# The order of the shift, the first attention products, turned z and the sum in a fused adaLN block

### What does this kernel compute?

```python
h = layernorm(x) * (1 + ca) + sa                 # x: 32 sequences x 256 tokens x 128
K = exp(h @ Wk1.T + bk1)
S = cumsum(K * h) / (cumsum(K) + 1e-6)
Q = sigmoid(h @ Wq1.T + bq1)
O_ar = S * Q
E = [0, h[1:] - O_ar[:-1]]
K2 = sigmoid(0.02 / sqrt(D) * (shifted(h) @ Wk2.T + bk2))
O_ma = cumsum(K2 * E) * shifted(q_activation(Q))
x = x + ga * ((O_ar + O_ma) @ Wproj.T + bproj)
h = layernorm(x) * (1 + cb) + sb
e = argmax(h @ centroids.T)
y = relu(expert_norm_e(h) @ W1[e] + b1[e]) @ W2[e] + b2[e]
x = x + gb * (h + y)
```

### What was edited?

On TensorE, the shift and the products with Oar of chunk c go ahead of the transposes of turned z of chunk c-3 (the first work of the round, directly behind the previous round's transposes of x). The shift now opens the accumulation in ps_proj. The residual goes behind turned z's transposes. On ScalarE, the copy of the sum goes ahead of turned x in every round, where before only the last round had it there.

```diff
             for c in range(-3, NC):
                 a, n, q, z = c + 3, c + 2, c + 1, c - 3
-                if in_a(z):
-                    turn_z(z)
                 if in_a(c):
+
                     wait(pe, s_x1, c)
                     if c == 0:
                         pe.wait_ge(s_mod, 4)
                         pe.wait_ge(s_shift, 16)
-                    pe.matmul(ps_proj[:, :], ident[:, :], x_in[:, c % XR, :, :].rearrange("p t d -> p (t d)"),
-                              start=True, stop=False)
                     pe.matmul(ps_proj[:, :].rearrange("p (s t d) -> p s t d", s=CS, t=L // P), ones_bf[0:3, :],
                               shift_in[:, CS * c:CS * c + CS, :].unsqueeze(2).to_broadcast([3, CS, L // P, D]),
-                              start=False, stop=False)
-                if in_a(z):
-                    logits(z)
-                    turn_back(z)
-                if in_a(c):
+                              start=True, stop=False)
                     pe.wait_ge(s_Oar, c + 1)
                     pe.wait_ge(s_wg, c + 1)
                     for t in range(CN):
                         s, l = t * P // L, t * P % L
                         pe.matmul(ps_proj[:, t * P:(t + 1) * P], Oar[:, c % 2, s, l:l + P], wg[:, CS * c + s, :],
                                   start=False, stop=False)
+                if in_a(z):
+                    turn_z(z)
+                if in_a(c):
+                    pe.matmul(ps_proj[:, :], ident[:, :], x_in[:, c % XR, :, :].rearrange("p t d -> p (t d)"),
+                              start=False, stop=False)
+                if in_a(z):
+                    logits(z)
+                    turn_back(z)
...
@@ ScalarE @@
             for c in range(-2, NC):
                 n, q, z, y, o = c + 2, c + 1, c - 3, c - 2, c - 1
                 i = c + 4
-                if c == NC - 1:
+                if in_a(o):
                     sum_of(o)
                 if in_a(n) and n != 1:
                     turned_x(n)
...
-                if in_a(o) and c < NC - 1:
-                    sum_of(o)
                 if in_a(z - 1):
 
                     rows_of(z - 1)
```

### What did one profiled run look like?

How to read it: one execution, slowest core, us unless ns; L and a number is a source line. 1 busy time by engine, 2 the same in 40 slices (tenths; PEclk the granted TensorE clock), 3 DMA queues, 4 the chain that set the end, 5 groups by cost and what they waited for, 6 DMA issues and landing times.

```text
span 326.3 us, 7874 instructions
## 1 busy us (share of the span) xinstructions
PE 288.3 (88%) x1909; PEld 232.5 (71%) x1909; DVE 252.9 (77%) x653; ACT 244.7 (75%) x538; POOL 236.8 (73%) x371
## 2 busy tenths in 40 slices
PE   7777899888989989897999999999999999988930
PEld 6544456565556656664779999999999999987920
DVE  4896998999999999989974677887655667658640
ACT  3876979999999999998979666667776777755500
POOL 7984364598888978988668878788888775745670
PEclk9997979999999999999999999999999999999985
DMA  7333288525548969654398889695887778777100
GB/s 214 100 105 85 77 219 257 140 86 177 159 159 211 222 176 253 129 129 145 102 289 276 270 276 355 202 306 177 265 247 224 211 223 230 235 214 241 53 18 0
DMA packets 49426, 60.84 MB, mean 186 GB/s; under 512 B 5557, under 2 KB 38095, under 8 KB 49379
## 3 DMA queue, kind: packets, MB, share of 16 engines
q1 hardware_dynamic: 42806, 43.11, 48.9%
q0 software_dynamic: 6368, 16.82, 14.3%
q10 hardware_dynamic: 208, 0.41, 0.3%
HBM read 39.90 MB, written 20.87 MB: 186 GB/s over the span
## 4 chain that ended last, share of the span: by engine, by line
PE 46%; POOL 26%; issue 15%; DVE 6%; ACT 3%; POOLq 1%; ACTq 1%; DVEq 0%
PE bank L863 18%; PE bank L835 13%; POOL expert_rows L543 9%; POOL zz L506 6%; POOL xh L498 6%; PE bank L839 6%; PE bank L848 2%; POOL wg L514 2%; PE bank L705 1%; PE bank L728 1%; DVE bn L1150 1%; DVE shared L1218 1%; PE bank L756 1%; POOL out_dram L618 1%; DVE shared L1252 1%
## 5 line engine op out<-in xcount | busy, mean ns | idle before, releaser
L618 POOL DMA_INDIRECT out_dram<-shared,ids x71 | 72.2, 1018 | 32.3 <-issue 11.8
L543 POOL DMA_INDIRECT expert_rows<-rows,slots x64 | 67.1, 1049 | 15.8 <-issue 15.4
L863 PE MATMUL bank<-w_all,shared 128*128 x568 | 69.2, 275 | 0.0
L863 PEld LDWEIGHTS bank<-w_all,shared 128*128 128x128 f32 x568 | 66.2, 192 | 0.0
L1063 ACT ACTIVATE shared<-bank,par 128x256 f32<-128x256 f32 x100 | 40.9, 471 | 17.9 <-PE bank L835 17.3
L835 PE MATMUL bank<-shared,early 128*128 128x256 f32 x200 | 47.8, 382 | 0.0
L506 POOL TENSOR_SCALAR zz<-rows,negm,rstd 128x128 f32<-128x128 f32 x64 | 32.3, 513 | 17.6 <-ACT rstd L1040 13.9
L1520 DVE TENSOR_TENSOR shared<-bank,b_bc 128x256 f32<-128x256 f32 (+1 forms) x42 | 14.8, 367 | 31.4 <-PE bank L863 30.6
L835 PEld LDWEIGHTS bank<-shared,early 128*128 128x128 f32 x200 | 36.1, 190 | 4.2
L498 POOL TENSOR_SCALAR xh<-x_in,negm,rstd 128x128 f32<-128x128 f32 x64 | 28.7, 459 | 5.4 <-DVE negm L1269 3.9
L1070 ACT ACTIVATE shared<-bank,par 128x128 f32<-128x128 f32 x64 | 18.8, 369 | 14.7 <-PE bank L839 14.7
(11 more groups left out here) (216 smaller groups left out, 663.4 us busy)
## 6 DMA issues: line engine op xcount, KB each, us to landing
early<-in_L_ffn_W_dram SPq DMA_DIRECT2D x25, 256.0 KB
x_in<-expert_rows SPq DMA_DIRECT2D x15, 385.0 KB, 4.2
rows<-in_L_ffn_W_dram SPq DMA_DIRECT2D x21, 256.0 KB
x_in<-in_L_attn_x_dram SPq DMA_DIRECT2D x16, 256.0 KB, 3.1
rows<-gates_rows SPq DMA_DIRECT2D x32, 128.0 KB, 5.1
full<-expert_rows SPq DMA_DIRECT2D x10, 385.0 KB, 4.7
expert_rows<-pad_rows SPq DMA_DIRECT2D x9, 385.0 KB, 9.1
full<-expert_rows SPq DMA_DIRECT2D x11, 192.5 KB, 3.0
```

The lines of the kernel that those rows point to most:

```text
L543: pool.indirect_dma_start(rows_dram, bass.IndirectOffsetOnAxis(ap=slots[:, c * CN + t:c * CN + t + 1], axis=0), rows[:, c % RR, t, :], Non ...
L618: pool.indirect_dma_start(out_rows, bass.IndirectOffsetOnAxis(ap=ids[:, u % IR, t:t + 1], axis=0), u_sb[:, k, t, :], None, bounds_check=T - 1,
L863: mm = pe.matmul(out_at(o, t), hid[:, k, f, t * P:(t + 1) * P], of_expert(w2_all, e, f * D, (f + 1) * D), start=(f == 0), stop=(f == FC - 1))
```

### How long did it take before?

| | |
|---|---|
| time, median of 3 runs | 326.64 us (326.0 to 326.7) |
| the profiled execution's own time | 328.2 us |
| its span | 326.3 us |
| busy share of the span: PE, DVE, ACT, POOL | 88%, 77%, 75%, 73% |
| busy share of TensorE's, VectorE's, ScalarE's and GpSimd's slices in attention | mostly 8 or 9 tenths each |
| PE idle ahead of the transposes of L705, ended by GpSimd's zz (L506) | 10.5 us in 8 waits |
| the same, ended by ScalarE's turned x (L958) | 10.3 us in 11 waits |

### Did it help?

The kernel now needs 1.0% more time.

The changed kernel takes 329.62 us, the median of 28 runs (326.82 to 331.84), and the kernel before, in as many runs on the same chips, 326.58 us. The ratio is 1.0103, with a 95% interval of 1.0079 to 1.0127: slower by 1.0%. The medians lie 3.0 us apart, and the ratio stands for 3.4 us. The forecast was 329.1 us.

What follows compares the result with a forecast made beforehand. It took a loop through ScalarE, VectorE and TensorE to bound steady attention rounds; ten exposed rounds about 0.25 us longer each add 2.5 us, MoE unchanged, for a forecast of 329.1 us, range 325.4 to 331.0.

Steps and rivals of the forecast that it cites:

- The loop, and its size: Steady attention rounds: turned z's transposes wait behind shift and eight Oar products, so turned z starts some 0.25 us later.
- The work taken out from behind the logits: TensorE's shift and first products leave the stretch behind the logits, where they delay nothing ScalarE waits for at once.
- The sum ahead of turned x: On ScalarE the sum fills the 0.37 us idle; by itself ScalarE would reach turned z about 0.4 us earlier.
- way to the faster side: ScalarE never waits ahead of turned z; ten to twelve rounds give back up to 0.4 us, about 322.5 us; faster 0.2.
- The first rounds: First attention rounds hide the loss, as the transposes wait for GpSimd's zz anyway: 10.5 us in 8 waits.
- Ten exposed rounds, +2.5 us: Ten attention rounds show the loss of about 0.25 us each, adding 2.5 us in sum.
- The experts' part: The MoE part of the kernel was taken to be unchanged by the change.

### Why the total was right and parts of the way to it were not

**The main cause of the 1.0%.** The change puts the transposes of turned z behind the products with Oar, and these can't begin before VectorE has made Oar out of ScalarE's tanh and before the sum and the shift are through. ScalarE idles 0.60 us each round for the transposes, where before it idled 0.37 us ahead of turned x. From tanh to turned z it takes 3.17 us instead of 2.90, and everything else in the round takes 6.43 us instead of 6.44. With the transposes alone put back to the head of the round, all else as changed, the rounds took 9.33 us and the kernel 324.38 us, a ratio to the kernel before of 0.9976 (0.9936 to 1.0016). With them behind the products the rounds take 9.61 us and the kernel 329.62 us, a ratio of 1.0103 (1.0079 to 1.0127).

**The loop, and its size.** The prediction had the products begin 0.97 us behind the end of tanh, the transposes 1.87 us behind it, and turned z 0.25 us late. The trace has the products at 0.88 us (103.69 to 104.57), the transposes at 1.87 us (105.56) and turned z 0.27 us late. The chain held: the sum and then the shift were last ahead of the products. Two of its terms were off and cancelled. The sum and the shift took less (the products stand 0.32 us behind the start of the shift, where it counted 0.39), and the eight products took 0.99 us up to the transposes, where it counted 0.9. With the shift taken out of the products' way the round fell to 9.51 us, and Oar's arrival was the next limit.

**The work taken out from behind the logits.** The prediction said that this delays nothing ScalarE waits for at once. That held. The keys (L749) begin 2.46 us behind turned z (96.60 to 99.06) instead of 3.36 (87.69 to 91.05), and ScalarE's stretch from turned z to tanh is 6.43 us against 6.44: the 0.9 us gained on TensorE is worth nothing there.

**The sum ahead of turned x, counted as a gain of about 0.4 us a round by itself.** This step failed. With that reordering alone a round stayed at 9.34 us. ScalarE's idle 0.37 us merely moved: it became 0.32 us ahead of turned z. Turned x and turned z share one PSUM bank, and the transposes of z begin 0.14 us behind the end of turned x both before the change and with the sum moved. The prediction computed when ScalarE would be free and did not ask what its next input waits for, although the profile had the row: TensorE idle 10.3 us in 11 waits ahead of these transposes, each ended by turned x. For the same reason its way to the faster side, 322.5 us by giving back 0.4 us a round, was closed. What a bank of its own for turned z would do, no run shows.

**The first rounds, said to hide the loss behind GpSimd's zz.** This failed too. From the first turned z to the second it is already 9.61 us (48.56 to 58.17), against 9.35 us before. The 10.5 us of waits that the profile put down to zz were on the weight-load queue for the most part (8.6 us between 45 and 160 us), and TensorE then waited on for turned x.

**Ten exposed rounds, +2.5 us.** The prediction counted ten rounds with a loss of 0.25 us each. All twelve rounds between the first and the thirteenth turned z are exposed. From the first to the eleventh the change adds 2.2 us (96.16 against 93.98). Nine of these ten rounds cost 0.27 us more each; the tenth, in which TensorE also turns the experts' parameters, is 0.19 us shorter than before (9.71 against 9.90), as this work no longer lies in the loop. The last two rounds add another 1.7 us in the traces (19.65 against 17.92), but half of that or more goes with TensorE's clock, 0.77 from 155 to 160 us in the changed kernel and 1.00 before. With the transposes of z back in their old place and nearly the same clock there, 0.76, the two rounds took 19.33 us, 0.3 us less than with the whole change. With the shift behind turned z, at a clock of 1.00, they took 18.71 us, 0.8 us more than before. So 0.3 to 0.8 us of the last two rounds can be laid to the order, about the 0.27 us a round of the others.

**The whole.** Steady and last rounds make 2.5 to 3.0 us, where the medians lie 3.0 us apart and the ratio stands for 3.4. The total was near in part by luck: the two rounds too few in the count and the one that the change shortens have opposite signs. The experts' part was taken to be unchanged; from the last turned z to the end it is 147.7 us against 148.7, and 147.9 to 148.2 in the traces with the sum moved alone, with the transposes of z put back and with the shift behind them, so that a change of less than 1 us would not be seen there. Between the kernel with the transposes of z in their old place (0.9976) and the changed one (1.0103) lie 4.1 us, and by the intervals 2 to 6; the rounds of the two traces account for 2.6. The rest is not traced to a cause.

**The filling rounds.** These are the rounds ahead of the first turned z. They were left out of the prediction's sum. In two of them TensorE waits 1.60 us for the sum in before, and 0.25 us once the sum goes first. This is one such wait in TensorE's timeline of before:

```profile
40.33 1.13 PE L771 MATMUL bank<-x_in,ident 128*128 128x512 f32 x2 [1.60 <-ACT rows L930]
```

and the same one with only the sum moved:

```profile
38.69 1.12 PE L771 MATMUL bank<-x_in,ident 128*128 128x512 f32 x2 [0.25 <-ACT rows L930]
```

Next come the stretches from one transposes of x (L811) to the next:

| kernel | stretch, us | length, us | TensorE busy, us | granted clock |
|---|---|---|---|---|
| before | 30.09 to 38.13 | 8.04 | 6.44 | 1.00 |
| before | 38.13 to 47.84 | 9.71 | 8.11 | 0.82 |
| only the sum moved | 29.96 to 37.84 | 7.88 | 6.76 | 1.00 |
| only the sum moved | 37.84 to 46.16 | 8.32 | 7.02 | 1.00 |

The first round of each kernel, at a clock of 1.00, is 8.04 us with the long wait and 7.88 us with the short one. With the sum behind turned x and TensorE's order changed it is 7.87 us, again with a wait of 1.60 us. So the wait itself costs 0.2 us at most. The 1.4 us in the second round go with the clock, 0.82 against 1.00. Whether the wait brought the clock down there is not shown: behind the same wait in the round before, the clock stayed at 1.00. The two kernels with the sum first and the transposes of z in their old place took 324.12 and 324.38 us against 325.75 us for the kernel before, but both intervals reach over 1.0, so that a gain is possible and not shown.

### What carries over to other kernels?

In a software pipeline that is bound by a loop over engines, an early slot on one engine is worth nothing unless the next thing in the loop can use it: follow the loop one step past the gap before counting it as gain. Work that waits for a fresh result should not stand ahead of work that the loop needs sooner, because an in-order queue passes the wait on. Shared buffers (here one bank for two transposed blocks) are part of the loop, and the profile shows them as waits ended by the reader. Work moved out of a stretch in which nobody waits for it gains nothing by itself.

### What did the runs show of the hardware?

The granted clock of TensorE in the rows is 1.00 (2.4 GHz), 0.50 (1.2 GHz) or a mean of the two over a stretch. In the one execution with the sum behind turned x and TensorE's order changed it was 0.89 from 50 to 140 us, where it was 1.00 before the change and with each of the other orders. It was 0.50 from 88 to 94 us, for instance, and the two products of the keys together took 1.91 us there instead of 1.02. The fall came some 2 us behind a wait of TensorE of 2.04 us ahead of the shift; behind the same wait of 2.04 us that ended at 109.08 no fall came. In the changed kernel the clock was 0.50 from 154 to 157 us, behind a wait of 1.36 us, and in the kernel before it stayed at 1.00 behind a wait of 1.75 us that ended at 153.05. A wait can thus be followed by a slower clock, and from its length these runs don't tell which is.

ScalarE's chain from turned z to tanh, 6.43 to 6.44 us in both kernels, is its own functions back to back, two table loads among them. The timeline of after:

```profile
107.24 1.28 ACT L966 ACT_TABLE_LOAD   x1
...
108.54 0.72 ACT L966 ACTIVATE shared<-shared,epsk 128x512 f32<-128x512 f32 x1
```

The load takes 1.28 us. The Trainium skill, ScalarE: Activation LUTs, section "What ACT_TABLE_LOAD costs", has the same figure for the load and a drain of about 1.38 us beside it, 2.66 us for a switch. Here the load begins 0.02 us behind the end of the function before it and the next function 0.02 us behind the load's, so that the switch takes 1.3 us; by the measurement, which decides, the two loads are 2.6 us of a round.

A wait that is put down to one engine can hide a second. With the shift moved behind turned z the profile named the sum as what released the products, but the sum had ended 0.31 us before their start and Oar 0.10 us before it. Comparing the ends of both with the start tells them apart.
